# An eight-core transformer block kernel: loads split and reordered, a shorter mask, tables of ScalarE loaded by hand, bias products on the full array, keys of later layers made between attentions

**Profile.** How to read it: one execution, slowest core, us unless ns; L and a number is a source line. 1 busy time by engine, 2 the same in 40 slices (tenths; PEclk the granted TensorE clock), 3 DMA queues, 4 the chain that set the end, 5 groups by cost and what they waited for, 6 DMA issues and landing times.

```text
span 186.7 us, 5032 instructions; the slowest of 8 cores (184.4 to 186.7 us)
## 1 busy us (share of the span) xinstructions
PE 175.4 (94%) x1946; PEld 162.3 (87%) x1946; DVE 105.6 (57%) x358; ACT 84.2 (45%) x228; POOL 21.1 (11%) x56
## 2 busy tenths in 40 slices
PE   7686999999999899998999999999999999999993
PEld 7575999999998787887888999989998899999992
DVE  2977572674626889268875761561654674345121
ACT  2321666545495254403531637365474246733330
POOL 6812010030000400030001100101000300010000
PEclk9996999999999999999999999999999999999999
DMA  5999999999000698000000000000000000000000
GB/s 142 236 292 347 339 308 353 377 333 337 25 4 0 225 340 333 11 0 4 2 4 0 2 4 0 4 0 0 4 5 0 0 4 0 5 0 18 0 0 14
DMA packets 3223, 18.99 MB, mean 102 GB/s; under 512 B 496, under 2 KB 1280, under 8 KB 2304
## 3 DMA queue, kind: packets, MB, share of 16 engines
q1 hardware_dynamic: 3056, 18.23, 30.0%
q10 hardware_dynamic: 144, 0.45, 0.6%
HBM read 18.55 MB, written 0.13 MB: 100 GB/s over the span
## 4 chain that ended last, share of the span: by engine, by line
PE 81%; DVE 8%; DMA 3%; issue 3%; ACT 1%; SPq 1%; POOL 1%; DVEq 0%; ACTq 0%
PE psH L1098 30%; PE psY L1098 27%; PE psS L1098 21%; DMA heads<-in_heads 3%; DVE m_pad L964 2%; PE psM L1098 1%; DVE x L1041 1%; PE psM L1243 1%; PE psS L1198 1%; PE psM L1254 0%; ACT hT L806 0%; PE psS L1171 0%; DVE gated_h L1063 0%; SPq L624 0%; DVE acc L1041 0%
## 5 line engine op out<-in xcount | busy, mean ns | idle before, releaser
L806 ACT ACTIVATE hT<-psH,small 128x128 f32<-128x128 f32 x128 | 36.7, 370 | 27.7 <-PE psH L1098 20.0
L1098 PE MATMUL psY<-moeA,hT 128*128 128x128 f32 x256 | 34.8, 278 | 0.9 <-DVE x L1041 0.6
L1098 PE MATMUL psH<-xnT,moeA 128*128 128x128 f32 x256 | 34.7, 278 | 0.0
L1098 PEld LDWEIGHTS psY<-moeA,hT 128*128 128x128 f32 x256 | 31.3, 192 | 2.1 <-ACT hT L802 0.8
L1098 PEld LDWEIGHTS psH<-xnT,moeA 128*128 128x128 f32 x256 | 31.5, 192 | 0.9 <-issue 0.4
L1041 DVE SCALAR_TENSOR_TENSOR x<-psY,comb,x 128x128 f32<-128x128 f32 x32 | 11.2, 350 | 27.4 <-PE psY L1098 23.9
L1098 PE MATMUL psH<-xnT,moeB 128*128 128x128 f32 x128 | 18.6, 280 | 0.0
L1098 PE MATMUL psY<-moeB,hT 128*128 128x128 f32 x128 | 17.9, 280 | 0.4 <-DVE x L1041 0.3
L1098 PEld LDWEIGHTS psY<-moeB,hT 128*128 128x128 f32 x128 | 15.8, 192 | 1.5 <-ACT hT L806 0.8
L802 ACT ACTIVATE hT<-psH 128x512 f32<-128x512 f32 x16 | 9.6, 597 | 16.0 <-PE psH L1098 14.6
L1098 PEld LDWEIGHTS psH<-xnT,moeB 128*128 128x128 f32 x128 | 16.2, 192 | 0.6 <-issue 0.2
(11 more groups left out here) (166 smaller groups left out, 253.7 us busy)
## 6 DMA issues: line engine op xcount, KB each, us to landing
moeA<-in_moe SPq DMA_DIRECT2D x4, 1024.0 KB, 13.9
moeB<-in_moe SPq DMA_DIRECT2D x1, 4096.0 KB, 36.1
moeA<-in_moe SPq DMA_DIRECT2D x1, 4096.0 KB, 16.6
gated_w<-in_gated SPq DMA_DIRECT2D x1, 1920.0 KB, 24.9
heads<-in_heads SPq DMA_DIRECT2D x3, 516.0 KB, 11.4
heads<-in_heads SPq DMA_DIRECT2D x3, 256.0 KB, 17.7
sel<-in_sel SPq DMA_DIRECT2D x1, 640.0 KB, 20.7
first<-in_first ACTq DMA_DIRECT2D x1, 437.0 KB, 3.7
```

What stands on the lines that cost most here:

```text
L806: last = act.activation(dst[:, cols], bank[:, cols], ACT.Relu if i == 2 else ACT.Gelu, bias=b1)
L1098: return pe.matmul(o, l, r, start=start, stop=stop)
```

**Timings so far.**

| what | value |
|---|---|
| time, median of 3 runs | 188.79 us (188.75 to 189.32) |
| the profiled execution: its time / the span of its slowest core | 188.78 us / 186.7 us |
| PE (TensorE matmul) busy | 175.4 us, 94% of the span, 1946 matmuls |
| of that on `still` (filler) | 12.1 us, 74 matmuls |
| DVE / ACT / POOL busy | 105.6 (57%) / 84.2 (45%) / 21.1 us (11%) |
| chain that ended last | PE 81%, DVE 8%, DMA 3%, issue 3% |
| HBM read | 18.55 MB |

**Task.**

```python
def _L0_xcond_ref(encoder_outputs, decoder_h_t, src_len, p_t, W_a, W_c):
    attn_start = jnp.maximum(p_t - 16.0, 0.0)
    attn_end = jnp.minimum(p_t + 16.0, src_len)
    mask = (idx[None, :] < attn_start[:, None]) | (idx[None, :] > attn_end[:, None])
    score = jnp.einsum('nqh,hk,nlk->nql', decoder_h_t, W_a, encoder_outputs)
    align = jax.nn.softmax(jnp.where(mask[:, None, :], -1000000000.0, score), axis=2)
    align = align * jnp.exp(-(idx[None, :] - p_t[:, None]) ** 2 / 128.0)[:, None, :]
    context = jnp.einsum('nql,nlh->nqh', align, encoder_outputs)
    return jnp.tanh(jnp.concatenate([context, decoder_h_t], axis=2) @ W_c.T)
...
x = x + L0_xcond(ctx, _layernorm(x), ...)      # window attention
x = x + L0_ffn(_layernorm(x), ...)             # 8 experts, 128 -> 512 -> 128, gelu, top 2, + b2, then a layer norm
x = x + L1_xcond(_layernorm(x), ctx, ctx, ...) # 16 heads, keys and values from ctx (120 tokens)
x = x + L1_ffn(_layernorm(x), ...)             # 16 gated experts of 64 and a shared one of 256
x = x + L2_xcond(_layernorm(x), ctx, ctx, ...) # as L1
x = x + L2_ffn(_layernorm(x), ...)             # 8 experts, relu, top 2, + b2
x = x + L3_xcond(_layernorm(x), ctx, ctx, ...) # as L1
x = x + L3_ffn(_layernorm(x), ...)             # 8 experts, gelu, top 2, no bias
```

**Modification.**

- Loads. `first` (437 KB) comes as four loads instead of one: the small tables on the sync queue, the weights that the window attention needs first, and `wcT` last, on ScalarE's queue. On the sync queue the keys' and values' weights of head layers 1 and 2 (516 KB each) no longer stand between the first and the second quarter of layer 0's experts but behind the experts and `wq` of layer 0; `wq` of layers 1 and 2 stand behind the gated weights.
- Mask. Four operations for both sequences and two at each use become two for each sequence and one at each use.
- Tables. Two tiny activations whose results nobody reads (`gelu_table`, `exp_table`) are put where the plan has them after the window's exponentials and after layer 0's last gelu.
- Bias products. `b2` is padded with zeros from 8 to 128 rows and `comb` to 128 columns, so that the transpose of `comb` and the product with `b2` use the full array.
- Keys and values of head layer w + 1 now depend on the end of attention (w, 0), and attention (w, 1) waits for them. Those of head layer 0 stay in the opening.
- The plan's costs, arrival times and tie breakers (`URGENCY`, some 450 numbers) are replaced, so the order of all engines may differ.

```diff
--- before.py
+++ after.py
@@ -42,7 +42,7 @@
 WINDOW, DEV_POW = 16.0, 128.0
-MASKED = 1.0e9
+MASKED = 1.0e30
 SCALE = float(HD) ** -0.5
@@ -79,14 +79,13 @@
     arrive = {}
-    for name, at in (("start", 0.9), ("x", 3.1), ("first", 4.4), ("lens", 4.4), ("keyrows", 6.0), ("heads0", 7.8), ("moe0", 11.0), ("small", 11.7),
-                     ("heads1", 13.2), ("heads2", 14.8), ("moe1", 18.0), ("moe2", 21.1), ("moe3", 24.2), ("wq", 26.6), ("gated", 34.2), ("moeB", 46.7)):
+    for name, at in (("start", 0.9), ("x", 3.2), ("first", 5.15), ("tables", 5.2), ("wc", 6.3), ("keyrows", 6.3), ("heads0", 9.9), ("moe0", 13.7), ("small", 14.3),
+                     ("moe1", 17.4), ("moe2", 20.5), ("moe3", 23.6), ("wq0", 24.5), ("heads1", 26.0), ("heads2", 27.6), ("gated", 35.5), ("wq1", 36.5), ("wq2", 37.3), ("moeB", 50.5)):
         arrive[name] = add("dma " + name, "arrive", name, cost=at)
-    tables = add("vector", "window_tables", cost=0.66, after=[arrive["first"], arrive["lens"]])
-    mask = add("vector", "window_mask", cost=1.84, after=[tables])
-    distance = add("pool", "window_gauss", cost=1.2, after=[arrive["first"], ("pool", "window_root", G - 1)])
+    tables = add("vector", "window_tables", cost=0.5, after=[arrive["tables"]])
+    distance = add("pool", "window_gauss", cost=1.2, after=[arrive["tables"], ("pool", "window_root", G - 1)])
     gauss = add("scalar", "window_gauss", cost=0.3, after=[distance])
@@ -95,13 +94,14 @@
         apply_ = add("vector", "window_apply", g, cost=0.28, after=[root], rank=0)
-        wv = add("tensor", "window_values", g, cost=0.24, after=[arrive["first"], arrive["first"], wac], rank=1)
+        wv = add("tensor", "window_values", g, cost=0.24, after=[arrive["first"], arrive["wc"], wac], rank=1)
         wvc = add("scalar", "window_values", g, cost=0.18, after=[wv])
         sc = add("tensor", "window_scores", g, cost=0.24, after=[fc, wac, wvc], rank=0)
-        mix = add("tensor", "window_mix_x", g, cost=0.23, after=[fc, arrive["first"]], rank=1)
-        sm = add("vector", "window_shift", g, cost=1.16, after=[sc, mask], rank=0)
+        mix = add("tensor", "window_mix_x", g, cost=0.23, after=[fc, arrive["wc"]], rank=1)
+        mask = add("vector", "window_mask", g, cost=0.5, after=[tables], rank=0)
+        sm = add("vector", "window_shift", g, cost=0.86, after=[sc, mask], rank=0)
         ex = add("scalar", "window_exp", g, cost=0.2, after=[sm])
...
@@ -110,6 +110,8 @@
+
+    add("scalar", "gelu_table", cost=0.15, after=[("scalar", "window_exp", 0), ("scalar", "window_exp", 1), gauss], rank=3)
@@ -120,16 +122,18 @@
-    chain = {"gelu": tanh[0], "hidden": None, "out": None, "project": turned[1], "y": tanh[1], "m": turned[0]}
+    chain = {"k": None, "v": None, "gelu": tanh[0], "hidden": None, "out": None, "project": turned[1], "y": tanh[1], "m": turned[0]}
     k_done, v_done = {}, {}
-    for w in range(HEAD_LAYERS):
+    def keys_and_values(w, last):
         for n in range(2):
-            last = add("tensor", "keys", w, n, cost=0.845, after=[arrive[f"heads{w}"], arrive["first"], last, k_done.get((w - 1, n))], rank=3)
+            last = add("tensor", "keys", w, n, cost=0.845, after=[arrive[f"heads{w}"], arrive["first"], last], rank=3)
             k_done[w, n] = add("vector", "keys", w, n, cost=0.76, after=[last, arrive["keyrows"], kb[w]], rank=4)
-        last = add("tensor", "values", w, cost=0.66, after=[turn, arrive[f"heads{w}"], arrive["first"], last, v_done.get(w - 1)], rank=4)
+        last = add("tensor", "values", w, cost=0.66, after=[turn, arrive[f"heads{w}"], arrive["first"], last], rank=4)
         v_done[w] = add("vector", "values", w, cost=0.73, after=[last], rank=5)
+
+    keys_and_values(0, None)
@@ -139,20 +143,24 @@
         fc = add("scalar", "heads_front", *a, cost=0.27, after=[fr], rank=0)
-        qu = add("tensor", "queries", *a, cost=0.893, after=[fc, arrive["wq"]] + list(v_done.values()), rank=0)
+        qu = add("tensor", "queries", *a, cost=0.893, after=[fc, arrive[f"wq{w}"], v_done[w], chain["v"]], rank=0)
         q = add("vector", "queries", *a, cost=0.75, after=[qu, qb], rank=0)
-        mm = add("tensor", "maxima", *a, cost=1.1, after=[q] + list(k_done.values()), rank=0)
+        mm = add("tensor", "maxima", *a, cost=1, after=[q, k_done[w, 0], k_done[w, 1], chain["k"]], rank=0)
         scored = [add("vector", "maxima", *a, n, cost=1.08, after=[mm], rank=0) for n in range(2)]
         sh = [add("vector", "shift", *a, n, cost=0.335, after=[mt], rank=0) for n in range(2)]
-        sc = add("tensor", "scores", *a, cost=1.08, after=sh, rank=0)
+        sc = add("tensor", "scores", *a, cost=1, after=sh, rank=0)
         for n in range(2):
             ex = add("scalar", "exp", *a, n, cost=0.92, after=[sc], rank=0)
-            o = add("tensor", "output", *a, n, cost=0.945, after=[ex], rank=0)
+            o = add("tensor", "output", *a, n, cost=0.9, after=[ex], rank=0)
         dv = add("vector", "divide", *a, cost=1.2, after=[o], rank=0)
         chain["project"] = x_done[g]
+        chain["k"] = chain["v"] = None
+        if g == 0 and w + 1 < HEAD_LAYERS:
+            keys_and_values(w + 1, x_done[g])
+            chain["k"], chain["v"] = k_done[w + 1, 1], v_done[w + 1]
@@ -176,7 +184,7 @@
         if i < 3:
-            b2 = add("tensor", "b2", *a, cost=0.35, after=[chain["m"]], rank=2)
+            b2 = add("tensor", "b2", *a, cost=0.24, after=[chain["m"]], rank=2)
         gelu, out, acc, first_acc = {}, {}, {}, {}
@@ -223,6 +231,8 @@
             (gated if i == 1 else experts)(i, g)
+        if i == 0:
+            add("scalar", "exp_table", cost=0.15, after=[chain["gelu"]], rank=2)
         for g in range(G if i < HEAD_LAYERS else 0):
...
@@ -401,6 +414,10 @@
             cost, table = cost + TABLE_LOAD, wanted
+        if key[0] == "tensor":
+            if mode not in (None, MODE_OF.get(key[1], "whole")):
+                cost += SWITCH
+            mode = MODE_OF.get(key[1], "whole")
         ended[key] = free[key[0]] = start + cost
@@ -238,144 +248,147 @@
 URGENCY = {
...
 }
@@ -457,8 +474,8 @@
         small = sb("small", [P, SMALL_N])
-        b2_0 = sb("b2_0", [E8, P])
-        b2_2 = sb("b2_2", [E8, P])
+        b2_0 = sb("b2_0", [P, P])
+        b2_2 = sb("b2_2", [P, P])
         gated_w = sb("gated_w", [P, GATED_N])
@@ -469,6 +486,7 @@
         half = sb("half", [P, G])
+        loaded = sb("loaded", [P, 2 * G])
         stats = {k: sb(f"stats_{k}", [P, G, 6]) for k in ("window", "heads", "experts", "post")}
...
@@ -629,6 +646,7 @@
             sp.dma_start(x[:, :], t["x"]).then_inc(s["x_in"], 16)
+            load(sp, first, "first", FIRST["iota"].start, FIRST_N, "tables_in")
             sp.dma_start(lens_i[:, :], t["lens"]).then_inc(s["lens_in"], 16)
@@ -636,16 +654,18 @@
             sp.dma_start(small[:, :], t["small"]).then_inc(s["small_in"], 16)
+            for n in range(1, MOE_PARTS):
+                load(sp, moeA, "moe0", n * part, (n + 1) * part, f"moe0_in{n}")
+            sp.wait_ge(s["b2_zeroed"], 2)
+            sp.dma_start(b2_0[0:E8, :], t["b2_0"]).then_inc(s["b2_in"], 16)
+            sp.dma_start(b2_2[0:E8, :], t["b2_2"]).then_inc(s["b2_in"], 16)
+            load(sp, heads[0], "heads0", HEADS["wq"].start, HEADS["wq"].stop, "wq_in0")
             for w in range(1, HEAD_LAYERS):
                 load(sp, heads[w], f"heads{w}", HEADS["wk"].start, HEADS_N, f"heads_in{w}")
-            sp.dma_start(b2_0[:, :], t["b2_0"]).then_inc(s["b2_in"], 16)
-            sp.dma_start(b2_2[:, :], t["b2_2"]).then_inc(s["b2_in"], 16)
-            for n in range(1, MOE_PARTS):
-                load(sp, moeA, "moe0", n * part, (n + 1) * part, f"moe0_in{n}")
-            for w in range(HEAD_LAYERS):
-                load(sp, heads[w], f"heads{w}", HEADS["wq"].start, HEADS["wq"].stop, f"wq_in{w}")
             sp.dma_start(sel[:, :], t["sel"]).then_inc(s["gated_in"], 16)
             sp.dma_start(gated_w[:, :], t["gated"]).then_inc(s["gated_in"], 16)
+            for w in range(1, HEAD_LAYERS):
+                load(sp, heads[w], f"heads{w}", HEADS["wq"].start, HEADS["wq"].stop, f"wq_in{w}")
             sp.dma_start(moeB[:, :], t["moe2"]).then_inc(s["moeB_in"], 16)
@@ -658,6 +678,10 @@
             pool.memset(half[:, :], -0.5).then_inc(s["half_ready"], 1)
+            pool.memset(b2_0[:, :], 0.0).then_inc(s["b2_zeroed"], 1)
+            pool.memset(b2_2[:, :], 0.0).then_inc(s["b2_zeroed"], 1)
+            for g in range(G):
+                pool.memset(comb[g][:, :], 0.0).then_inc(s["comb_zeroed"], 1)
             pool.wait_ge(s["half_ready"], 1)
...
@@ -725,7 +749,9 @@
         def _(act):
-            act.dma_start(first[:, :], t["first"]).then_inc(s["first_in"], 16)
+            load(act, first, "first", FIRST["waT"].start, FIRST["waT"].stop, "first_in")
+            load(act, first, "first", FIRST["ctxT"].start, FIRST["ident"].stop, "first_in")
+            load(act, first, "first", FIRST["wcT"].start, FIRST["wcT"].stop, "wc_in")
```

(93 more changed lines are left out.)

247 lines of the change are left out of this document (114 added, 133 removed).

**Forecast.** The prediction took TensorE, busy for 94% of the span, as the bound. Its terms, -5.5 (opening) + 3.0 (sets later) - 0.8 (bias products) - 0.7 (mask and table), sum to -4.0 us: 184.8 us, between 182.0 and 187.8.

**Outcome.** Faster: a run takes 2.0% less time than it did.

The changed kernel takes 184.73 us (median of ten executions) against 188.77 us. One of the ten took 207.02 us, with the cores of one die at a lower clock; the other nine lie between 184.08 and 185.36 us with a median of 184.39 us, and the ratio leaves that one out. The ratio is 0.9795, with a 95% interval of 0.9765 to 0.9825: about 4.0 us faster, as forecast. The profiled execution took 184.3 us, with spans of 181.7 to 182.5 us over the cores (before: 188.78 us, spans 184.4 to 186.7 us).

A forecast was written before the change was run, and what follows sets the result against it.

The forecast's parts named there:

- TensorE sets the time, and only stretches where it stands or runs filler can be won: Whole kernel: TensorE is busy 94% of the span, so gains come only where it stands still or works on nothing.
- The opening gives 5.5 us: Opening: without the two later sets of keys and values, the first experts start sooner, gaining 5.5 us.
- about 15 us: Opening: predicted start of the experts without the later sets, instead of first expert matmuls at 19.38 us.
- The two sets cost 3.0 us later: After the opening: the moved sets take back 5.0 us of TensorE, less 1.68 us filler at 58 to 62 us; perhaps 3.0.
- The bias products give 0.8 us: Four bias products: each takes 0.41 us where two full-array matmuls take 0.22, giving 0.8 us together.
- Mask and tables bring 0.7 us ahead: Opening: the shorter mask and the early table move its start by some 0.7 us.

**Why the prediction was right in its time, and wrong in its sum.**

**The outcome and its cause.** The change made the kernel 4.0 us faster (188.77 to 184.73 us; 184.8 was forecast). The main cause is the move of the later keys and values out of the opening, together with a new order of all engines that can use it. Put back in the opening, with all else of the change kept, the kernel took 187.42 us: the move is worth 2.7 us. Of these, 0.9 us may be due to where that run put its VectorE steps, since TensorE waited that long for one of them; that leaves 1.8 us by this estimate. The other 1.2 to 2.1 us are gained without the move. The move is no gain by itself: made alone in the old order, it took the kernel from 188.6 to 193.36 us.

**"TensorE sets the time, and only stretches where it stands or runs filler can be won": held in the main.** Averaged over the eight cores, the last matmul came 3.0 us earlier. TensorE's empty time (idle plus filler) fell by 2.3 us of that, and the rest by 0.6 us, about what the bias products on the full array save.

**"The opening gives 5.5 us": this step failed.** It took the later keys for the reason why the experts began late. With the keys gone, the experts' first matmul came at 17.4 us on the median core, against 17.2 before; their first out-product came 2.1 us earlier, and attention (0, 0), of head layer 0 and sequence 0, ended 3.0 us earlier, although some 4.9 us of key and value products had left the stretch. With the keys back, all else as in the change, it ended 3.3 us later; that, the 0.9 us wait included, was measured in place of the 5.5 us. Empty time in the first 20 us even rose, from 9.4 to 10.6 us. The opening is a chain of small steps (loads, mask, layer norm, transpose, copies), and the keys were good filler in its waits. The forecast's "about 15 us" was also 0.5 us short of its own figures (13.2 + 2.3); the 2.3 us had no row, and in the changed kernel the same way took 2.6 us, with two copies of keys on VectorE in between. The forecast read TensorE's in-order wait on core 1 (2.07 us for the second set's weights) as the cost of the whole kernel. On core 7 of the same trace it was 0.70 us. Moved alone, the keys left waits of 1.50 and 1.44 us in that opening, and the first out-product came at 22.0 us against 21.9. So the forecast should have walked the chain that remains when the keys are out, and looked at a second core.

**"The two sets cost 3.0 us later": this step failed in the other direction.** From the end of attention (0, 0) to the last matmul, the changed kernel takes 126.1 us on the median core and the one before 125.7, though it does some 4.9 us more key work there; with the keys back in the opening, all else as in the change, it is 125.2 us. So the two sets cost 0.9 us there. Empty time fell from 7.5 to 4.9 us between 58 and 100 us: the first set replaced filler as forecast (16 filler matmuls from 58 to 68 us became 2). Between 100 and 150 us it fell from 2.6 to 1.3, of which most (2.6 to 1.7) comes without the move: the new order has no filler left from 140 to 148 us, where there were 1.67 us. The forecast counted only filler next to the keys' new places, and said nothing on what a new order of all engines does. From the end of attention (0, 0), the old order with the move takes 129.8 us, and still 130.2 us behind the change's own opening, against 126.1 us.

**"The bias products give 0.8 us": held, a little smaller.** They dropped from 0.41 to 0.22 us each in two of the places compared and saved 0.09 us of busy time in another; in the one where products of 32 columns come right before, they stayed at 0.42. On 8 rows again, the changed kernel's median core took 182.7 us instead of 182.05 (over all executions), so the term measures 0.7 us.

**"Mask and tables bring 0.7 us ahead": did not come.** Without the placed table loads the kernel took 184.80 us, the same. Sequence 0's window attention was added at 14.8 us on the median core, 0.9 us later than before, and sequence 1's at 15.5 us, 7.0 us earlier; how much of either is the mask and how much the order was not separated. On the slowest core, VectorE stood 1.3 us for the second of two small loads (landed at 7.0 us), with sequence 1's normalise behind it, and TensorE waited 2.1 us. With `lens` issued first the time was 184.28 us, no measurable gain, and VectorE waited for the small tables instead, 1.2 us.

**The slowest core was in no step of it.** The metric is the slowest of eight. In the profiled executions the median core's last matmul gained 2.5 us and the slowest core's 4.2; over all executions the spans gained 2.8 and 4.0 us. Core 1 of the kernel before waited 2.07 us for weights and then ran at a granted clock of 0.72 from 14 to 20 us, where core 3 had 1.00. Its core 6 waited 2.15 us for the first keys' weights and then had 0.64 from 10 to 14 us; these two ended last. (Core 0 lost clock before 14 us as well, and ended with the median.) In the changed kernel six cores lost clock too, after waits of 1.71 to 2.09 us, but all before 14 us, where TensorE decides less, and they ended within 0.8 us of each other. That the waits are what let the clock fall is argued from such rows; no run isolates it.

So the total agreed by luck. The first two terms were each more than 2 us too large, and their difference of 2.5 us happened to be close to the measured 3.3 - 0.9 = 2.4 us. The last two, 1.5 us together, stood for 1.2 us, though one of them did not come and the slowest core's part was in neither. What stays open is which of the new order's many swaps matter. A kernel with the change's order up to the end of sequence 0's first experts and the old order, with the keys moved, from there on took 191.90 us. It shows that the late part of the new order is worth about 4 us once the keys are there (130.2 against 126.1 us); it can't tell for the opening, since it lost 3.4 us where the two orders meet.

**What to carry to other kernels.**

Independent work in a latency-bound opening is filler with a purpose: before moving it out, follow the chain that is left without it, or the freed time is only a new wait (here the move alone made the kernel 4.7 us slower). A move between stages and the order of all engines around it are one change; try each with the other, and judge both by idle plus filler time of the bounding engine in each stage. A step put back by hand brings waits of its own: look for waits that neither kernel has before reading its time as the price of the move. Read the rows on the median core as well as on the slowest one, because one core's wait and clock can be mistaken for the kernel's.

**What the runs showed of the hardware.**

- The granted clock differs between cores that run the same program: in the kernel with the keys moved alone it was 1.00 on core 3 and 0.52 on core 2 from 20 to 26 us, with 51 and 26 matmuls done, and their last matmuls ended 3.9 us apart. The kernel before had a spread of 2.4 us, the changed one 0.8.
- Where the clock falls matters more than whether: in the changed kernel six cores had 0.88 on average over the first 14 us and ended within 0.8 us of the two others; in the kernel before, core 1 had 0.72 from 14 to 20 us and ended 2.0 us behind the median.
- A wait of about the same length does not always cost clock: with the keys moved alone, cores 2 and 3 both waited 1.49 us for the normalised x; core 2 had 0.50 from 20 to 24 us and core 3 stayed at 1.00.
- Of two small loads issued one after the other on one queue (61 KB and 1 KB), the second took 5.0 to 5.4 us to land, the first 3.0 to 3.6, in both orders (core 5).
- In the run without the placed table loads, the compiler's own load did not wait for the data of its activation: it started at 17.71 us, right behind the copy before it, and the activation followed at 19.00 us. It took 1.28 us. The Trainium skill ("ScalarE activation tables: per-element evaluation and per-set limits", What a function is on this engine) gives 1283 ns between functions of different sets; the trace agrees.
